# Strassen's scheme for four pairs of row blocks in the last product of a two-layer graph kernel

## The edit

Seven row blocks are multiplied as before, then four pairs of row blocks by Strassen's scheme, then the sixteenth block as before. A pair's two row blocks, the even and odd blocks of the contraction, and the left and right 256 columns form the two-by-two matrices. The four mixed right operands are made once (`mix(0)` and `mix(1)`, one for each half of the contraction) and the four mixed left operands for each pair (`mix(2)` to `mix(5)`); sums are formed in fp32 by VectorE in tiles of 128 x 1024, scaled by a quarter, and split again into fp16 high (ScalarE) and low (VectorE). They are written over blocks that are no longer read. Each pair is then seven products of 24 matmuls of 256 columns in four banks, and `merged` puts them together on VectorE with three small tiles. The order of the row blocks changes to ROWS. Only the first two row blocks are interleaved now, not four.

```diff
+    ROWS = (0, 1, 2, 3, 4, 5, 14, 6, 7, 8, 9, 10, 11, 12, 13, 15)
+    PLAIN = 7
+    PAIRS = 4
@@ ScalarE
+            def mix_high(w):
+                order = (0, 2, 1, 3)
+                for s in range(4):
+                    act.wait_ge(mix_sum, 4 * w + s + 1)
+                    if w == 2:
+                        act.wait_ge(x5_ready, J)
+                    if w == 3:
+                        act.wait_ge(x5_ready, J + 2)
+                    if w == 4:
+                        act.wait_ge(x5_ready, PLAIN)
+                    if w == 5:
+                        act.wait_ge(prod, 7)
+                    nc.scalar.activation(mixed_out(w, order[s], 0), mixed(w)[(1, 0, 2, 3)[s]], ACT.Copy,
+                                         scale=0.25).then_inc(mix_hi, 1)
+            def p1_copy(r):
+                act.wait_ge(prod, 7 * r + 2)
...
+                nc.scalar.activation(part1, ps[:, pair_bank(r), 0:FH]..., ACT.Copy,
+                                     scale=c4[:, g:g + 1]).then_inc(p1_copied, 1)
@@ VectorE
+            def mix(w):
+                v = mixed(w)
+                def part(n):
...
+                    nc.vector.tensor_tensor(v[n], hi, lo, ALU.add).then_inc(mix_part, 1)
+                def low(s):
+                    dve.wait_ge(mix_hi, 4 * w + s + 1)
+                    f, n = (0, 2, 1, 3)[s], (1, 0, 2, 3)[s]
+                    nc.vector.scalar_tensor_tensor(out=mixed_out(w, f, 1), in0=v[n], scalar=0.25, in1=mixed_out(w, f, 0),
+                                                   op0=ALU.mult, op1=ALU.subtract).then_inc(mix_lo, 1)
+                if w == 0:
+                    dve.wait_ge(u_free, NB)
+                if w == 1:
+                    dve.wait_ge(ld_ust, 16)
+                    dve.wait_ge(x5_ready, 2)
+                part(0)
+                part(1)
+                part(2)
+                nc.vector.tensor_tensor(v[1], v[0], v[1], ALU.subtract if w < 2 else ALU.add).then_inc(mix_sum, 1)
+                part(3)
+                nc.vector.tensor_tensor(v[0], v[2], v[0], ALU.subtract).then_inc(mix_sum, 1)
...
+                    nc.vector.tensor_tensor(v[2], v[1], v[2], ALU.subtract).then_inc(mix_sum, 1)
+                low(0)
+                nc.vector.tensor_tensor(v[3], v[3], v[2], ALU.subtract).then_inc(mix_sum, 1)
+                for s in range(1, 4):
+                    low(s)
+            def merged(r):
+                # seven scalar_tensor_tensor that read PSUM and four more operations, of 256 columns each,
+                # each behind the product it reads; the last two count x5_free; then
+                nc.vector.bn_stats(bst[:, 0:6], ts[:, i, :]).then_inc(bs_done, 1)
+                nc.vector.bn_stats(bst[:, 6:12], ts[:, 1 - i, :]).then_inc(bs_done, 1)
...
+            mix(0)
+            moments(NB)
+            moments(NB + 1)
+            mix(1)
+            moments(NB + 2)
+            mix(2)
+            moments(NB + 3)
+            moments(NB + 4)
+            mix(3)
+            moments(NB + 5)
+            moments(NB + 6)
+            mix(4)
+            merged(0)
+            mix(5)
+            for r in range(1, PAIRS):
+                merged(r)
@@ TensorE
             for k in order[:H]:
-                for b in range(J):
-                    times_u(b, [k], ps[:, y_bank(b), :], full, x5_ready)
-            for b in range(J):
-                times_u(b, order[H:], ps[:, y_bank(b), :], full, x5_ready)
-            for b in range(J, NB - 1):
-                if b < 2 * J:
-                    pe.wait_ge(u_free, NB)
-                else:
-                    pe.wait_ge(x5_free, b - J + 1)
-                times_u(b, order, ps[:, y_bank(b), :], full, x5_ready)
+                for p in range(2):
+                    times_u(p, [k], ps[:, y_bank(p), :], full, x5_ready)
+            for p in range(2):
+                times_u(p, order[H:], ps[:, y_bank(p), :], full, x5_ready)
+            for p in range(2, PLAIN):
+                times_u(p, order, ps[:, y_bank(p), :], full, x5_ready)
+            def product(cell, right, bank, n):
+                m, q = cell
+                for kp in range(H):
+                    for a, t in ((at_hi, 0), (at_hi, 1), (at_lo, 0)):
+                        mm = nc.tensor.matmul(ps[:, bank, n * FH:(n + 1) * FH], a[:, 2 * kp + q, m * P:(m + 1) * P],
+                                              right(kp, t), start=(kp == 0 and a is at_hi and t == 0),
+                                              stop=(kp == H - 1 and a is at_lo))
+                mm.then_inc(prod, 1)
+            for r in range(PAIRS):
+                m0, m1 = pair_rows(r)
+                s1, s2, s3, s4 = FORMS[r]
+                bank = pair_bank(r)
+                pe.wait_ge(x5_free, (J, PLAIN, PLAIN + 2, PLAIN + 4)[r])
+                product((m0, 0), u_part(0, 0), bank, 0)
+                product((m0, 1), u_part(1, 0), bank, 1)
+                pe.wait_ge(mix_lo, 4 * (r + 3))
+                product(s2, t_part(1), bank + 1, 0)
+                product(s3, t_part(2), bank + 1, 1)
+                product(s1, t_part(0), bank + 2, 0)
+                product(s4, u_part(1, 1), bank + 2, 1)
+                product((m1, 1), t_part(3), bank + 3, 0)
+            pe.wait_ge(x5_free, PLAIN + 6)
```

More of the change, by code:

```diff
@@ L39, in build @@
     EARLY = 2
+    FH = F // 2
+    ROWS = (0, 1, 2, 3, 4, 5, 14, 6, 7, 8, 9, 10, 11, 12, 13, 15)
+    PLAIN = 7
+    PAIRS = 4
+    FORMS = (((2, 0), (2, 1), (3, 0), (7, 0)), ((4, 0), (4, 1), (5, 0), (5, 1)),
+             ((14, 0), (14, 1), (9, 0), (11, 0)), ((6, 0), (6, 1), (7, 1), (13, 0)))
     LAST = (slice(0, 3 * F // 4), slice(3 * F // 4, F))
@@ L83, in build @@
         c4 = sb("c4", [P, NS], F32)
+        c4x4 = sb("c4x4", [P, NS], F32)
+        c4x16 = sb("c4x16", [P, NS], F32)
         rowsum = sb("rowsum", [P, NB, 2], F32)
@@ L110, in build @@
         nat_l = nat[:, :, :].rearrange("p j n -> p (j n)").bitcast(F16).rearrange("p (j h t c) -> p j h t c", j=J, h=2, t=2)
+        at_hk = at_hi[:, :, :].rearrange("p (k t) c -> p k t c", t=2)
+        at_lk = at_lo[:, :, :].rearrange("p (k t) c -> p k t c", t=2)
+        mix_s = [t[:, h * H:h * H + H, 0:2 * P].bitcast(F32) for t in (at_hi, at_lo) for h in range(2)]
+        bb_f = bb[:, :, :, :, :].rearrange("p n a k f -> p (n a k f)")
+        mix_t = [t.rearrange("p (k b c) -> p k b c", b=2, c=P) for t in (
+            bb_f.bitcast(F32)[:, 0:2 * F], bb_f.bitcast(F32)[:, 2 * F:4 * F], nat[:, 1, 0:2 * F], nat[:, 1, 2 * F:4 * F])]
+        t_outer = [sa[:, :, :, :].rearrange("p n k f -> p (n k f)").bitcast(F16).rearrange(
+            "p (k t f) -> p k t f", k=J, t=2), bb_f.rearrange("p (k t f) -> p k t f", k=J, t=2)]
+        pool3 = [t[:, h * J:h * J + J, 1, 3 * P:4 * P].bitcast(F32) for t, h in ((at_hk, 0), (at_hk, 1), (at_lk, 0))]
+        part1, part2, part3 = pool3
         xr = at_hi[:, :, N // 2:N].bitcast(F32)
@@ L204, in build @@
         st_end = sem("st_end")
+        c4_more = sem("c4_more")
+        mix_part = sem("mix_part")
+        mix_sum = sem("mix_sum")
+        mix_hi = sem("mix_hi")
+        mix_lo = sem("mix_lo")
+        prod = sem("prod")
+        p1_copied = sem("p1_copied")
+        merge = sem("merge")
         def z_home(k):
@@ L230, in u_bank, with y_bank, pair_rows, pair_bank @@
             return (TB if i // J % 2 == 0 else 0) + i % J
-        def y_bank(b):
-            return TB + b if b < J else b % J
+        def y_bank(p):
+            return TB + p if p < J else p - J
+        def pair_rows(r):
+            return ROWS[PLAIN + 2 * r], ROWS[PLAIN + 2 * r + 1]
+        def pair_bank(r):
+            return TB if r % 2 == 0 else 0
+        def u_cell(h, q, t, n):
+            u = q_u[:, :, t, n * FH:(n + 1) * FH] if h == 0 else z[:, H:NB, t, n * FH:(n + 1) * FH]
+            return u.rearrange("p (k q) (b c) -> p k q b c", q=2, c=P)[:, :, q, :, :]
+        def t_cell(h, f, t):
+            v = z[:, J * h:J * h + J, t, :] if f < 2 else t_outer[h][:, :, t, :]
+            return v[:, :, f % 2 * FH:(f % 2 + 1) * FH].rearrange("p k (b c) -> p k b c", c=P)
+        def a_cell(t, m, q):
+            return t[:, :, q, m * P:(m + 1) * P]
+        def mixed(w):
+            if w < 2:
+                v = mix_t if w == 0 else [t.rearrange("p (k b) c -> p k b c", b=2) for t in mix_s]
+                return v
+            return mix_s
+        def mixed_out(w, f, t):
+            if w < 2:
+                return t_cell(w, f, t)
+            return a_cell((at_hk, at_lk)[t], *FORMS[w - 2][f])
         def u_home(i):
@@ L357, in _ @@
                 sp.wait_ge(st_x1[i], 16 * (NB // 2))
-                sp.dma_start(xe[:, i, :], x1_d[i]).then_inc(ld_xe[i], 16)
+                sp.dma_start(xe[:, i, :], x1_d[ROWS[i]]).then_inc(ld_xe[i], 16)
             for m in range(NB - 1):
@@ L361, in _ @@
                 sp.wait_ge(ln_out, NB + m + 1)
-                sp.dma_start(out_blk[m], x1t[:, i, :]).then_inc(st_o[i], 16)
```

(147 more changed lines are left out.)

## The program it belongs to

```python
# layer 0: quantised graph layer
xq = round(min(x, 1) * 15)                      # 2048 x 512
wq = round(|clip(w_norm / 3)| * 7) * sign(w)    # 512 x 512
q  = quantised relu(xq @ wq)                    # integers 0..15
x1 = layernorm(x + adj @ q * const)             # adj is 2048 x 2048, fp32

# layer 1: normalised adjacency, applied after a constant matrix
A   = (adj + adj.T) * 0.5 + eye
A   = dinv[:, None] * A * dinv[None, :]         # dinv = rowsum(A) ** -0.5
y   = (1e-8 * ones) @ A @ x1                    # as the reference writes it, (Coefficient2 @ A) @ x
```

```python
def _L1_gnn_ref(x, Coefficient2, A):
    A_c = jax.lax.stop_gradient(A)
    adj = adjacent_mat((A_c + A_c.T) * 0.5)
    y = Coefficient2 @ adj
    y = y @ x
    return y
x = _layernorm(x + _L0_gnn_ref(x, adj, ...), axis=-1)
x = _layernorm(x + _L1_gnn_ref(x, adj, adj), axis=-1)    # Coefficient2 is adj, A is adj
```

## Where the time went without the edit

| | |
|---|---|
| time, median of 3 (lowest, highest) | 524.8 us (524.24, 525.12) |
| profiled execution, its own time | 526.28 us |
| its span | 524.5 us |
| PE busy | 515.2 us (98%) |
| DVE busy | 319.1 us (61%) |
| ACT busy | 189.3 us (36%) |
| from 370 to 440 us: PE / DVE / ACT / POOL busy | 70.00 / 13.03 / 6.00 / 8.07 us |
| from 440 to 500 us: PE / DVE / ACT / POOL busy | 60.00 / 9.27 / 4.56 / 5.04 us |
| granted clock of TensorE, mean | 0.995 |
| reload of 256 KB of `x1`, from issue to landing, median | 2.7 us |
| last matmul starts, last DMA is issued | 519.33 us, 522.22 us |

### Its profile

How to read it: one execution, slowest core, us unless ns; L and a number is a source line. 1 busy time by engine, 2 the same in 40 slices (tenths; PEclk the granted TensorE clock), 3 DMA queues, 4 the chain that set the end, 5 groups by cost and what they waited for, 6 DMA issues and landing times.

```text
span 524.5 us, 6687 instructions
## 1 busy us (share of the span) xinstructions
PE 515.2 (98%) x2571; PEld 269.6 (51%) x2571; DVE 319.1 (61%) x480; ACT 189.3 (36%) x345; POOL 102.6 (20%) x187
## 2 busy tenths in 40 slices
PE   7999999999999999999999999999999999999996
PEld 7788757465554444444444444444444444444444
DVE  4898688987797789889889879830031111211122
ACT  3689767887482134424324233320011100010000
POOL 2664000535236626200000000000020100010001
PEclk9999999999999999999999999999999999999999
DMA  8900543939589854332332323203022121112111
GB/s 292 401 29 1 179 183 113 341 117 290 205 182 247 315 177 138 126 121 82 119 118 83 120 81 121 82 0 120 1 80 82 40 81 40 41 40 81 40 42 40
DMA packets 36216, 65.45 MB, mean 125 GB/s; under 512 B 11096, under 2 KB 11864, under 8 KB 36056
## 3 DMA queue, kind: packets, MB, share of 16 engines
q1 hardware_dynamic: 33792, 57.55, 33.6%
q0 software_dynamic: 2240, 7.34, 3.6%
q10 hardware_dynamic: 152, 0.13, 0.1%
HBM read 50.33 MB, written 11.53 MB: 118 GB/s over the span
## 4 chain that ended last, share of the span: by engine, by line
PE 93%; ACT 2%; DVE 1%; DMA 1%; issue 1%; POOL 1%; SPq 0%; POOLq 0%; DVEq 0%; ACTq 0%
PE ps L1182 32%; PE ps L1160 32%; PE ps L1089 18%; PE ps L1035 6%; PE ps L1056 4%; PE ps L1020 1%; DMA at_lo<-in_L_gnn_weight_dram 1%; ACT dump L484 1%; ACT at_hi L492 1%; ACT bb L527 0%; PE ps L992 0%; DVE dump L650 0%; POOL bb L430 0%; SPq L244 0%; ACT x1t L515 0%
## 5 line engine op out<-in xcount | busy, mean ns | idle before, releaser
L1160 PE MATMUL ps<-nat,bb 128*128 128x512 f16 x768 | 165.9, 379 | 0.0
L1160 PEld LDWEIGHTS ps<-nat,bb 128*128 128x128 f16 x768 | 75.1, 98 | 90.6
L790 DVE SCALAR_TENSOR_TENSOR lnb<-ps,c,lnb 128x512 f32<-128x512 f32 x31 | 23.2, 748 | 131.1 <-PE ps L1182 130.2
L1089 PE MATMUL ps<-q_u,at_hi 128*128 128x512 f16 x256 | 97.0, 379 | 0.0
L1089 PE MATMUL ps<-q_u,at_lo 128*128 128x512 f16 x256 | 97.0, 379 | 0.0
L548 ACT ACTIVATE bb<-sa,dk 128x512 f16<-128x512 f32 x64 | 44.0, 717 | 113.3 <-DVE sa L806 68.8
L515 ACT ACTIVATE x1t<-lnb,rv 128x512 f32<-128x512 f32 x31 | 25.1, 810 | 165.0 <-POOL rv L422 165.0
L1182 PE MATMUL ps<-q_u,at_hi 128*128 128x512 f16 (+2 forms) x272 | 76.7, 366 | 0.0
L1182 PE MATMUL ps<-nat,at_hi 128*128 128x512 f16 (+2 forms) x272 | 76.7, 366 | 0.0
L822 DVE SCALAR_TENSOR_TENSOR bb<-sa,dk,bb 128x512 f16<-128x512 f32 x64 | 46.2, 748 | 20.3 <-ACT bb L548 20.2
L415 POOL TENSOR_TENSOR rv<-mv,cst 128x1 f32<-128x1 f32 x15 | 2.9, 191 | 279.0 <-DVE mv L795 279.0
(11 more groups left out here) (112 smaller groups left out, 486.2 us busy)
## 6 DMA issues: line engine op xcount, KB each, us to landing
sa<-in_adj_dram SPq DMA_DIRECT2D x32, 512.0 KB, 3.6
nat<-in_adj_dram SPq DMA_DIRECT2D x29, 512.0 KB, 7.6
lnb<-in_x_dram SPq DMA_DIRECT2D x16, 256.0 KB, 3.9
x_scratch<-x1t POOLq DMA_DIRECT2D x16, 256.0 KB, 3.7
lnb<-x_scratch SPq DMA_DIRECT2D x16, 256.0 KB, 2.7
out_dram<-x1t SPq DMA_DIRECT2D x15, 256.0 KB, 2.1
at_hi<-in_x_dram SPq DMA_DIRECT2D x3, 1024.0 KB, 13.5
z_scratch<-bb POOLq DMA_DIRECT2D x12, 256.0 KB, 5.5
```

Of the source, the lines that this page charges most:

```text
L1089: mm = nc.tensor.matmul(ps[:, m % J, :], a[:, k, m * P:(m + 1) * P], q_sb[:, k, :], start=(k == 0 and a is at_hi), stop=(k == NB - 1 and a ...
L1160: mm = nc.tensor.matmul(ps[:, u_bank(i), :], bb[:, n % 2, a, kk, j * P:(j + 1) * P], z[:, k, t, :], start=(k == 0 and a + t == 0), stop=(k ...
```

## Forecast, written ahead of the run

TensorE's columns were taken to bound the last product. From 524.8 us, less 10.1 for four pairs, plus 1.3 for a late x1 and 0.7 of further stall, came 516.7 us, range 513.8 to 521.5.

## Timing with the edit

Faster: a run takes 1.8% less time than it did.

| | median us | ratio to before, 95% interval |
|---|---|---|
| before | 524.8 (524.24 to 525.67, 5 runs) | |
| after | 515.23 (514.85 to 515.59, 5 runs) | 0.9815 [0.9804, 0.9826] |

The kernel is 9.6 us, or 1.9%, faster. The forecast was 516.7 us.

The account below looks back on a forecast made before the run.

Parts of the forecast that it names:

- TensorE's columns bound the stretch: Last product: one unbroken TensorE piece of 165.9 us, 816 matmuls, sets the time while what feeds and frees it keeps up.
- Price of a matmul of 256 columns: On TensorE: estimated 109 ns, from 216 ns at 512 columns and 56 at 128, weight load hidden at either width.
- The term of the gain: Last product on TensorE: a pair goes from 20.75 to 18.2 us, so four pairs remove 10.1 us.
- The mixes hide behind TensorE: VectorE's added mixes, about 93 us for six, are done before TensorE wants the fourth pair's operands and banks.
- 15.5 us for a mix: On VectorE: twelve operations of 1024 columns, eight plain sums at 1.2 us, such operations otherwise taking 1.28 and 1.38 us.
- 4 us of slack: Fourth pair: merged(1) frees its banks near 477 us, TensorE wants them near 481.
- The 1.2 us put on a plain sum: On VectorE: each of a mix's eight plain sums of 1024 columns was put at 1.2 us.
- 1.3 us for a late reload of x1 at the end: Last block: its first part waits about 1.3 us for x1, as the reload waits for the normalised rows.
- 0.7 us of further stall: Some more stall, called likely and given no place, adds 0.7 us.
- The case for a slower kernel: Mixes take 18.5 us each, the fourth pair waits over 10 us for operands and banks: 527 us; chance of slower 0.07.

## Afterwards

### Why the prediction was right in its mechanism and 1.5 us too high

The main cause of the outcome is that four pairs need 672 matmuls of 256 columns, 73.36 us, where the kernel before had 384 of 512 columns, 82.88 us, on an engine that never waits in this stretch. With an eighth product put back into each pair, and nothing else touched, the kernel took 525.52 us, which is the whole gain given back.

- **TensorE's columns bound the stretch: right.** The forecast said so from an unbroken chain of 165.9 us. With all mixes left out the time was 515.13 us, against 515.23 with them.
- **Price of a matmul of 256 columns, estimated at 109 ns between the rows for 128 and 512: right.** It measured 109.2, and 109.2 again in the kernel before when eight of its blocks were multiplied in halves, at 525.64 us.
- **The term of the gain, 10.1 us: 0.6 too large.** The trace gives 82.88 - 73.36 = 9.52. Most of the difference is arithmetic: the forecast wrote 168 x 0.109 as 18.2 us where it is 18.3, and with its own prices worked out in full the term is 9.7 us.
- **The mixes hide behind TensorE: right, with the slack sized wrong.** Forecast were 15.5 us for a mix, 93 for six, and 4 us of slack before TensorE would have had to wait for the fourth pair; measured were 13.6 us for a mix that waits for nothing, 84.6 for six, and 14 us. Two things were wrong with the price. Operations were taken to cost too much: twelve of 1.22 us make 14.6, while the forecast put the four splits at 1.28 to 1.38 from other operations, and its 15.5 is 0.4 above the most that its terms add up to. And durations were added up: operations of 1024 columns last 1.22 us but start 1.14 apart, which takes off another 1.0 us, and in the merges those of 256 columns last 0.48 and start 0.39 apart. Against that stand 2.8 us for which VectorE waited for ScalarE's high parts in two of the mixes; the forecast had named such gaps, but only in its slower case. The 1.2 us put on a plain sum was right as a duration.
- **1.3 us for a late reload of x1 at the end, and 0.7 us of further stall: neither occurred.** The merges of the last two pairs did stand for their reloads, as forecast, 5.4 and 5.2 us, but VectorE caught up each time and was waiting for TensorE again before the pair's products were done. So only the last operation of the last merge was left when TensorE finished the fourth pair. The last reload was issued at 502.71 us and took 3.0; VectorE read the last block's first part at 505.94, waiting for TensorE and not for the DMA. The tail from the last matmul's end, 4.9 us, is as long as before. It was close: the reload landed only about 0.2 us ahead of that part. The two terms, less the 0.6 by which the gain was too large, are 1.4 of the 1.5 us of the miss, so part of the closeness of the forecast is luck: two errors of opposite sign.
- **The case for a slower kernel, mixes of 18.5 us that make 527 us: a real one, borne out by a run.** With four operations more in each mix a mix took 18.9 us and the kernel 526.64, slower than before the change. But the path was another, and the near agreement with 527 is luck. The forecast put all of it on one wait of over 10 us at the fourth pair; in fact it was waits of 2.8 and 4.4 us at the third and fourth pair, 3.3 us of matmuls at a clock that had fallen after them, and 1.9 us at the tail for the late x1. With two operations more in each mix nothing was lost (515.35 us). The real mixes were 13.6 to 15.7 us, so the case did not arise.

The rows that show VectorE waiting for TensorE, not for the reload, at the end of the changed kernel (start us, duration us, and in brackets the idle time before and what ended it):

```profile
498.11 0.48 DVE L1028 SCALAR_TENSOR_TENSOR lnb<-ps,c4x,lnb 128x256 f32<-128x256 f32 x1 [1.42 <-PE ps L1435]
...
505.94 0.62 DVE L1188 SCALAR_TENSOR_TENSOR lnb<-ps,c,lnb 128x384 f32<-128x384 f32 x1 [5.94 <-PE ps L1399]
```

The stretches of plain matmuls took no part in the gain: the first seven blocks took 72.52 us in every kernel.

### What to carry to other kernels

When a tensor product is bound by streamed columns, a scheme with seven products in place of eight gives back one eighth of those columns (10.4 of 82.9 us here), less what narrower matmuls cost (0.84 us here; 2.5 ns for each matmul added by the halving, as 768 narrow ones took 0.96 us more than 384 wide ones). This holds as long as the engine that makes the sums is through before TensorE asks. Count that engine in the order of its program, with durations measured for the same form and with the spacing of starts: here the slack was forecast as 4 us and measured as 14. Then find the edge, since 15.5 us more of VectorE work cost nothing and the next 16 us cost 11.

### What the runs showed of the hardware

**GpSimd is slowed nearly fourfold by VectorE's sums.** The same three small operations behind each row block's moments, on the timeline of GpSimd, first in the changed kernel while VectorE forms the sums for the third pair, then in the same kernel with all mixes left out:

```profile
426.57 1.07 POOL L470 TENSOR_TENSOR rv<-mv,cst 128x1 f32<-128x1 f32 x1 [2.46 <-DVE mv L894]
427.72 1.42 POOL L475 TENSOR_TENSOR rv<-rv,nhalf 128x1 f32<-128x1 f32 x1
429.23 1.81 POOL L477 TENSOR_SCALAR rv<-mv,rv 128x1 f32<-128x1 f32 x1
```

```profile
426.21 0.19 POOL L470 TENSOR_TENSOR rv<-mv,cst 128x1 f32<-128x1 f32 x1 [9.18 <-DVE mv L887]
426.48 0.55 POOL L475 TENSOR_TENSOR rv<-rv,nhalf 128x1 f32<-128x1 f32 x1
427.13 0.27 POOL L477 TENSOR_SCALAR rv<-mv,rv 128x1 f32<-128x1 f32 x1
```

1.2 us of chain becomes 4.5, so a normalised row, and with it the next reload of x1, comes over 3 us later. It cost the kernel no time, but it did cost VectorE some of its lead: in the mix for the fourth pair, ScalarE's program has the normalising of a row block ahead of the high parts, that block was held up by GpSimd, and VectorE then stood 1.96 us for the first high part. This is read from the trace and was not tested by itself. The rows of GpSimd and ScalarE there:

```profile
452.92 0.76 POOL L477 TENSOR_SCALAR rv<-mv,rv 128x1 f32<-128x1 f32 x1
```

```profile
453.72 0.81 ACT L570 ACTIVATE x1t<-lnb,rv 128x512 f32<-128x512 f32 x1 [2.67 <-POOL rv L477]
454.44 1.99 ACT L625 ACTIVATE at_hi<-at_hi 128x1024 f16<-128x1024 f32 x2
```

The Trainium skill, in "SBUF — State Buffer", section "SBUF: two separate sides", says that a VectorE operation with two SBUF inputs and a GpSimd operation that reads SBUF exclude each other from a shared pair of ports for a whole instruction; the traces agree, as all the sums beside these rows have two SBUF inputs and the slowing goes when they go.

**A short wait of TensorE costs its clock as well.** In the kernel with four more sums in each mix, TensorE waited 2.8 and 4.4 us, and the pair behind each wait took 1.7 and 1.6 us longer than the 18.3 us that it costs without one. The granted clock there had a mean of 0.75 over 6.8 us and of 0.74 over 6.4, partly at 1.2 and partly at 2.4 GHz.

**A VectorE operation that waits for the one just before it starts later.** Sums of 1024 columns start 1.14 us apart in the mixes and 1.33 us apart where each waits for the semaphore of the last.

**The matmuls took no notice of VectorE.** 672 matmuls of 256 columns took 73.36 us, whether VectorE was busy for 50 us of them or for 23, and 336 of 512 columns took 72.52 us, whether it was busy for 65 us or for 10.
